# Moving one of eight shared expert tiles behind the routed tiles

### What is the reference?

```python
# x: (8, 512, 256), after x = x + attention(layernorm(x), context)
def _expert(x, w_up, w_down):          # up (256, 1024), down (1024, 256)
    h = gelu(x @ w_up)
    return h @ w_down
xn = _layernorm(x)
shared_out = _expert(xn, shared_up[0], shared_down[0])
probs = softmax(xn @ router_w)                       # 8 experts
top_k_prob, top_k_idx = top_k(probs, 2)
gates = einsum(top_k_prob, one_hot(top_k_idx, 8))
routed_out = sum(gates[..., e:e+1] * _expert(xn, routed_up[e], routed_down[e]) for e in range(8))
return x + (shared_out + routed_out + xn)
```

### What was edited?

The shared tile of the last batch (tile 7) runs after all routed tiles. Seven shared tiles come first. The residual rows of batch 7 are copied from `start` to `out` early, so that the routed results of that batch are added to them there; behind the last of these scatters the rows are loaded back from `out` into `acc`, the late tile adds its result, and they are stored again. The shared weights (two transfers of 1 MB) are loaded and split a second time for it, by the way of the routed weights, and the buffer numbers of the routed tiles are swapped.

```diff
-    HEAD = B
+    LATE = 1
+    HEAD = B - LATE
...
-        return Tile(T=k * 2 + (HEAD + i), c0=k * (2 * FT) + FT * (HEAD + i), u=i, wu=1 - i, r=k * 2 + i, k=k)
+        return Tile(T=k * 2 + (HEAD + i), c0=k * (2 * FT) + FT * (HEAD + i), u=1 - i, wu=1 - i, r=k * 2 + i, k=k)
...
+    def late():
+        return Tile(T=HEAD + ROUTED, c0=FT * (HEAD + BIG) + 4 * SMALL, u=0, wu=0, r=ROUTED, k=ROUTED // 2, batch=B - 1, parts=(HEAD + 1) // 2)
...
-        last = [small(SMALL // 2 - 1, 0), small(SMALL // 2 - 1, 1), small(SMALL // 2, 0), None, None]
-        for n in range(3):
+        last = [small(SMALL // 2 - 1, 0), small(SMALL // 2 - 1, 1), small(SMALL // 2, 0), late(), None, None]
+        for n in range(4):
             body(*last[n:n + 3])
...
                 sp.wait_ge(s_out, 16 * (b + 0))
-                for n in range(ACCS, B):
+                for n in range(ACCS, HEAD):
                     load_acc(n)
+
+                sp.dma_start(out_rows[B - 1], start[B - 1].rearrange("(p t) d -> p t d", p=P)).then_inc(s_out, 16)
         store(HEAD - 3)
         sp.wait_ge(s_scatall, 1)
         for i in range(2):
-            load_rows(row_of(i, False), i, False)
+            load_rows(row_of(i, False), 1 - i, False)
...
+        sp.wait_ge(s_wlo, FT * ROUTED - FT // 2)
+        load_up(0, shared_up[0])
+        sp.wait_ge(s_wlo, FT * ROUTED)
+        load_down(0, shared_down[0])
+        sp.wait_ge(s_up, small(SMALL // 2, 0).c0)
+        load_part(B - 1, 0)
+
         sp.wait_ge(s_back, 64 * BIG + 32 * SMALL)
-        sp.wait_ge(s_out, 16 * B)
+        sp.dma_start(acc[(B - 1) % ACCS], out_rows[B - 1]).then_inc(s_acc[B - 1], 16)
+        sp.wait_ge(s_y, HEAD + ROUTED + 1)
+        sp.dma_start(out_rows[B - 1], acc[(B - 1) % ACCS]).then_inc(s_out, 16)
+        sp.wait_ge(s_out, 16 * (B + 1))
...
-                if t.r is not None and (not t.half or isinstance(t.r, int) and t.r == BIG):
+                if t.r is not None and t.batch is None and (not t.half or isinstance(t.r, int) and t.r == BIG):
 
                     pe.wait_ge(s_yv, t.r + 1)
```

More of the change, by code:

```diff
@@ L1611, in big @@
     def big(k, i):
-        return Tile(T=k * 2 + (HEAD + i), c0=k * (2 * FT) + FT * (HEAD + i), u=i, wu=1 - i, r=k * 2 + i, k=k)
+        return Tile(T=k * 2 + (HEAD + i), c0=k * (2 * FT) + FT * (HEAD + i), u=1 - i, wu=1 - i, r=k * 2 + i, k=k)
     def small(k, i):
-        return Tile(T=k * 2 + (HEAD + BIG + i), c0=k * FT + (FT * (HEAD + BIG) + 4 * i), u=i, wu=1 - i, half=True,
+        return Tile(T=k * 2 + (HEAD + BIG + i), c0=k * FT + (FT * (HEAD + BIG) + 4 * i), u=1 - i, wu=1 - i, half=True,
                     r=k * 2 + (BIG + i), k=k + BIG // 2)
+    def late():
+        return Tile(T=HEAD + ROUTED, c0=FT * (HEAD + BIG) + 4 * SMALL, u=0, wu=0, r=ROUTED, k=ROUTED // 2, batch=B - 1, parts=(HEAD + 1) // 2)
     def weights_of(t):
@@ L1641, in own_weights @@
         return t is not None and t.r is not None
-    assert BIG % 2 == 0 and SMALL % 2 == 1 and HEAD % 2 == 0 and ACCS < B <= 2 * ACCS
+    assert BIG % 2 == 0 and SMALL % 2 == 1 and HEAD % 2 == 1 and LATE == 1 and ACCS < B <= 2 * ACCS
     def loaders(sp):
@@ L1730, in sync @@
                     e = expert(i)
-                    load_up(i, routed_up[e])
-                    load_down(i, routed_down[e])
+                    load_up(1 - i, routed_up[e])
+                    load_down(1 - i, routed_down[e])
             if b > 0:
@@ L1760, in sync @@
             for i in range(2):
-                refill(k * 2 + i, i, False)
+                refill(k * 2 + i, 1 - i, False)
         with sp.Fori(0, SMALL // 2) as k:
             for i in range(2):
-                refill(k * 2 + (BIG - 2 + i), i, True)
-        refill(ROUTED - 3, 0, True)
+                refill(k * 2 + (BIG - 2 + i), 1 - i, True)
+        refill(ROUTED - 3, 1, True)
+        sp.wait_ge(s_wlo, FT * ROUTED - FT // 2)
[4 more added lines that the diff above has]
+        load_part(B - 1, 0)
         sp.wait_ge(s_back, 64 * BIG + 32 * SMALL)
-        sp.wait_ge(s_out, 16 * B)
+        sp.dma_start(acc[(B - 1) % ACCS], out_rows[B - 1]).then_inc(s_acc[B - 1], 16)
+        sp.wait_ge(s_y, HEAD + ROUTED + 1)
+        sp.dma_start(out_rows[B - 1], acc[(B - 1) % ACCS]).then_inc(s_out, 16)
+        sp.wait_ge(s_out, 16 * (B + 1))
         for name in ("out", "xn"):
@@ L2003, in body @@
                 act.wait_ge(s_dn, t.c0 + t.steps)
-                if t.k is not None and not t.half and not isinstance(t.r, int) and t.u == 0:
+                if t.k is not None and not t.half and not isinstance(t.r, int) and t.u == 1:
                     for s_at, n_at in done["stage"]:
```

### Where does the old version spend its time?

The page is one execution under the profiler, slowest core; times in us unless marked ns, Lnnn a source line. Parts: engine busy times, 40 slices in busy tenths (PEclk is TensorE's granted clock), DMA queues, the critical chain, the costliest instruction groups (busy, mean ns, idle before and its releaser), DMA issues. The chain is left out here.

```text
span 2219.6 us, 48819 instructions
## 1 busy us (share of the span) xinstructions
PE 2160.7 (97%) x18002; PEld 1584.8 (71%) x18002; DVE 1777.8 (80%) x2389; ACT 1349.1 (61%) x1937; POOL 338.3 (15%) x299
## 2 busy tenths in 40 slices
PE   6999999999999999999999999999999999999997
PEld 5666666666666666666666666665888899999997
DVE  7999989899899988989989898898543555566774
ACT  6675676567467566656756665564433555556774
POOL 2110000011011001001100010001473032333222
PEclk9999999999999999999999999999999999999999
DMA  7335335334433522542352362223484354455773
GB/s 263 90 116 163 92 108 177 91 94 137 136 89 111 176 85 86 161 133 86 109 169 85 111 182 89 69 69 128 170 287 134 105 152 133 123 138 147 223 227 72
DMA packets 152802, 295.14 MB, mean 133 GB/s; under 512 B 34624, under 2 KB 78528, under 8 KB 150592
## 3 DMA queue, kind: packets, MB, share of 16 engines
q1 hardware_dynamic: 134688, 261.98, 38.2%
q0 software_dynamic: 17664, 30.45, 5.8%
q10 hardware_dynamic: 288, 0.26, 0.0%
HBM read 178.82 MB, written 79.20 MB: 116 GB/s over the span
## 5 line engine op out<-in xcount | busy, mean ns | idle before, releaser
L1030 ACT ACTIVATE probs<-scores 128x1024 f32<-128x1024 f32 x512 | 503.3, 1025 | 337.6 <-PE scores L745 327.8
L871 PE MATMUL sum_ps<-probs,v_nat 128*64 128x512 f32 x2056 | 479.3, 599 | 9.4 <-DVE probs L1229 9.4
L1335 DVE TENSOR_TENSOR sums<-sums,probs 128x1024 f32<-128x1024 f32 x384 | 470.2, 1225 | 12.5
L745 PE MATMUL scores<-q_split,k_split 64*128 64x512 f32 x3072 | 416.0, 395 | 1.8 <-ACT probs L1030 1.8
L1229 DVE TENSOR_SCALAR probs<-probs 128x2048 f32<-128x2048 f32 x256 | 313.1, 1223 | 106.0 <-ACT probs L1030 104.7
L1897 PE MATMUL sum_ps<-down,hid_split 128*128 128x256 f32 x2640 | 352.8, 283 | 6.6 <-DVE acc L2043 4.6
L1897 PEld LDWEIGHTS sum_ps<-down,hid_split 128*128 128x128 f32 x2640 | 340.7, 191 | 23.9 <-issue 9.4
L1871 PE MATMUL scores<-xT,up 128*128 128x512 f32 (+1 forms) x1680 | 348.0, 349 | 0.0
L745 PEld LDWEIGHTS scores<-q_split,k_split 64*128 64x128 f32 x3072 | 284.0, 186 | 56.2 <-ACT probs L1030 5.9
L871 PEld LDWEIGHTS sum_ps<-probs,v_nat 128*64 128x64 f32 x2056 | 134.1, 136 | 240.3 <-issue 188.5
L2034 DVE TENSOR_TENSOR hid_split<-hid,hid_split 128x512 fp32r<-128x512 f32 x205 | 141.8, 692 | 195.2 <-ACT hid_split L1961 194.2
(11 more groups left out here) (226 smaller groups left out, 2172.4 us busy)
## 6 DMA issues: line engine op xcount, KB each, us to landing
k_two<-k_two SPq DMA_DIRECT2D x252, 128.0 KB, 2.3
w_all<-wpack SPq DMA_DIRECT2D x60, 512.0 KB, 4.4
raw<-L_ffn_routed_up SPq DMA_DIRECT2D x27, 1024.0 KB, 6.3
raw<-L_ffn_routed_down SPq DMA_DIRECT2D x27, 1024.0 KB, 5.8
rden<-rden_rows SPq DMA_DIRECT2D x128, 128.0 KB, 2.9
ctx_parts<-stage SPq DMA_DIRECT2D x28, 512.0 KB, 3.4
ctx_all<-ctx_parts SPq DMA_DIRECT2D x14, 1024.0 KB, 7.3
sorted_rows<-zero POOLq DMA_DIRECT2D x64, 162.5 KB, 2.5
```

The source lines that it names most:

```text
L745: last = pe.matmul(scores[j % 2][:, head], k_split[i][own, a, j * P:(j + 1) * P], q_split[i][own, m], start=n == 0, stop=n == 2)
L871: last = pe.matmul(sum_ps[64 * head:64 * head + 64, p % 2], v_nat[p // 2 % 2][:, j, cols:cols + 64], probs[:, j % PROBS, head], start=j == ...
L1030: act.activation(probs[:, j % PROBS], scores[j % 2][:], ACT.Exp, scale=float(HD) ** -0.5).then_inc(s_exp, 1)
L1335: v.tensor_tensor(to, to, probs[:, j % PROBS], ALU.add).then_inc(s_add, 1)
```

### What were the times without the change?

| what | before |
|---|---|
| median of 3 runs | 2219.36 us (2214.92 to 2220.4) |
| profiled execution, its own time | 2221.24 us |
| its span in the trace | 2219.6 us |
| TensorE (PE) busy | 2160.7 us (97%) |
| VectorE (DVE) / ScalarE (ACT) busy | 1777.8 us (80%) / 1349.1 us (61%) |
| first down product of the shared tiles 6 and 7 begins | 1700.86, 1724.65 us |
| scatters into the sorted rows, issue to landing | least 2.4, median 3.7, most 8.4 us |
| scatters into `out`, issue to landing | least 3.6, median 5.4, most 8.8 us |
| row loads of 520 KB (two, from 1701.9 us), median to landing | 3.8 us |

### What was predicted before the run?

TensorE was taken to set the pace with its work unchanged; the tail falls from 13.46 us to 1.22 + 3.5 + 6 = 10.7 us, a gain of about 2.7 us. Likeliest 2216.5 us, range 2211 to 2222.

### Did it help?

The edit hardly moved the run time (-0.36%).

| what | before | after |
|---|---|---|
| median, compared (8 runs each) | 2218.26 us | 2208.61 us |
| lowest to highest | 2214.22 to 2222.31 us | 2202.43 to 2211.79 us |
| ratio to before, 95% interval | | 0.9964 [0.9953, 0.9975] |
| profiled execution, its own time | 2221.24 us | 2211.28 us |
| its span in the trace | 2219.6 us | 2209.6 us |

The account below looks back on a forecast made before the run.

Parts of the forecast that it names:

- TensorE sets the pace and the sum of its work stays: Reordered stretch: TensorE 90% busy or more after the first slice, same 8 shared and 27 routed tiles, only seams move.
- The sorted rows come in time although they are needed a tile earlier: Seam before the routed tiles: transposes move about 23.8 us forward to 1705.2, row loads land by about 1699, some 6 us slack.
- the slowdown of up to 9 us that the prediction feared: Same seam: slow scatters and row loads make TensorE wait, kernel about 2226 us; slower by over 0.3% given 0.09.
- Two scatters at the end give way to an addition and a store: Kernel's end: addition of 1.22 us and plain store of 3.5 us replace the scatters behind TensorE, gain about 2.7 us.
- So some 6 us of closing follow that any ending pays: Kernel's end: last scatter landed near 2213.5 us, the remaining 6 us to the span's end stay after the change.

### Why the prediction missed the size

**Main cause of the measured outcome.** The kernel took 2208.61 us in place of 2218.26 us (ratio 0.9964), because GpSimd no longer works at the end of the program. Behind TensorE's last product there were 13.46 us before the change and 4.70 us after it (the tail), 8.76 us less. The larger part is the DRAIN, an instruction with which each engine closes; GpSimd's took 5447 ns in both traces. Before, it began at 2213.9 us, behind the last scatter; after, at 2192.9 us, under the late tile, the shared tile that the change puts behind the routed ones. When a wait put GpSimd's DRAIN behind the last store again, with everything else of the change kept, the tail was 10.43 us and the ratio to the kernel before 0.9988 [0.998, 0.9997]; when the wait held it only to the late tile's addition, the tail was 7.41 us. So 10.43 - 4.70 = 5.7 us of the gain are this closing, and the other 13.46 - 10.43 = 3.0 us are two scatters replaced by an addition and a plain store.

**TensorE sets the pace and the sum of its work stays: right.** From the first down product of the sixth shared tile to TensorE's last product the traces have 528.46 us before and 528.46 us after, and between 528.08 and 528.47 us in the three experiments. The reading that all of the page's slices after the first show TensorE 90% busy or more overlooks the last one, which shows 7 tenths, as the idle end lies in it; the sum does not use it.

**The sorted rows come in time although they are needed a tile earlier: right.** The row loads were issued at 1691.51 us and the transposes ran at 1704.55 us, where about 1694 and 1705.2 had been reckoned. TensorE did not wait, and the slowdown of up to 9 us that the prediction feared did not come. The residual rows of the late tile, loaded back from 2192.31 us in 3.4 us, were there long before the addition at 2204.94 us, as reckoned.

**Two scatters at the end give way to an addition and a store: right.** The prediction reckoned 1.22 us for the addition, 3.5 us for the store and a gain of 2.7 us. The trace has 1.23 us, 3.0 us to the landing, and the runs put the gain of this part at 3.0 us.

**"So some 6 us of closing follow that any ending pays": wrong, and this is the step that failed.** The prediction saw the idle 6 us behind the last scatter, took them for a cost of every program and kept them in the new tail of 10.7 us. The 6 us between the landing of the last scatter (about 2213.3 us) and the end of the span (2219.6 us) were real, but they belonged to one engine, GpSimd: 0.6 us up to its DRAIN and 5447 ns of DRAIN. After the change 0.4 us lie between the landing of the store at 2209.2 us and the end. With 0.4 us in place of 6 the same sum gives 1.22 + 3.5 + 0.4 = 5.1 us for the new tail, near the 4.70 us measured, and about 2211 us from the 2219.36 us it started from. The 2208.61 us measured lie 2.4 us lower: 1.1 us because the kernel before itself had a lower median in the comparison (2218.26 us), 0.4 us by the tail, and 0.9 us that the tail does not explain. The chain of work that ended last, as the profile follows it, ends with the last scatter and has no line for what follows; the rows of the sequencers at the close of the program had the answer before the change was run: GpSimd's DRAIN of 5447 ns from 2213.9 us, with SyncE ready since 2213.4 us.

**Two other readings were tried and fell.** One is that the accumulating scatters need some microseconds to settle: with GpSimd's DRAIN held back to the last store it took 5372 ns, though it began 17 us after the last scatter had landed. The other is that the late tile itself brings the gain: with all eight shared tiles in front, and only the last routed tile's result stored plainly and not added into its rows, the tail was 4.9 us and the ratio to the kernel before 0.9962. The late tile is a way to cover GpSimd's end, and it covers it wholly: there the DRAIN was over at 2198.4 us, 11 us ahead of the end.

**What the row of a DRAIN shows.** A row of a DRAIN could be a disguised wait for something else. Here a wait put ahead of GpSimd's DRAIN, as an instruction of its own, moved its start from 2192.9 to 2208.9 us and left its length at 5.4 us. The Trainium skill, Perfetto Trace Analysis, section "Sequencer-only Instruction (DRAIN, etc)", says that the profile shows such an instruction only from the moment its semaphores are satisfied to the end of its execution. The runs agree in so far as the wait did not lengthen the row; it stood ahead of the DRAIN and not in it. At the close of this kernel's own program SyncE's DRAIN takes 12 or 13 ns and GpSimd's 5284 to 5447 ns, and at its opening four engines take 7 to 10 ns and GpSimd 168 or 169 ns. The Trainium skill, VectorE: DVE Perf Modes, section "The DRAIN you can't avoid", states about 12 ns, constant, for the DRAINs of the runtime's preamble and postamble on all five engines. SyncE's closing row is near that figure and GpSimd's is not, and for this end the measurement decides.

**What stays open.** What GpSimd does in these 5.4 us no run shows. The DRAIN with which it opens the program, at 0.5 us, takes 168 or 169 ns in the five traces, so the length is not a fixed price of the instruction; whether a program without GpSimd's scatters would close as late was not tried. The start of the sixth shared tile lies between 1672.1 and 1677.8 us in the five traces; this variation of the attention part is as large as the closing itself, and no part of it is put down to the change. It is also why the tails, and not the medians, carry the split into 5.7 and 3.0 us.

### What carries over to other kernels?

Split the end of a kernel into what each engine still has to do behind its last useful instruction, and look for the engine whose closing rows end last, before a stretch of idle time is booked as a cost of every program. Where GpSimd issues the last transfer, its closing DRAIN (5.3 to 5.4 us here) comes on top of the transfer; work that GpSimd has no share in, put behind its last scatter, hides both, once it lasts longer than the landing and the DRAIN together: the late tile did, while a plain store that landed 8.1 us after the last scatter's issue left SyncE waiting 1.6 us for the DRAIN. Moving work of the pacing engine to the end gained nothing by itself here: TensorE's 528.46 us stayed 528.46 us.

### What did the runs show of the hardware that was not expected?

- The closing DRAINs differ widely by engine, in five traces: GpSimd 5284 to 5447 ns, TensorE's weight loader 2315 to 2322 ns, VectorE 730 to 1264 ns, ScalarE 306 to 867 ns, SyncE 12 or 13 ns.
- The length of GpSimd's closing DRAIN hardly depends on how long ago its last scatter landed: 5447 ns when that was 0.6 us earlier, 5372 ns when it was 17 us ago. At the opening of the program the same instruction of GpSimd took 168 ns (the kernel before):

```profile
L2300 POOLq DRAIN  x1: 168/168/168, 0.5 to 0.5; - x1
```

- A plain store on idle queues landed in 2.0 us for 256 KB and in 3.0, 3.0 and 3.4 us for 512 KB, where 512 KB stores of the kernel before had taken 8.4 us in the busy stretch of the shared tiles.
